# A transformer block with two mixture-of-experts FFNs: routing weights broadcast by DMA instead of by TensorE, and the FFN blocks in another order

## The diff under test

The combine weights are no longer spread by TensorE. VectorE writes them once, unsplit; TensorE transposes them near the end of the chunk before, ScalarE copies 64 rows to SBUF, and a DMA writes them to a buffer in DRAM, from where eight DMAs read them back, each row to 64 partitions (`cw`). VectorE now multiplies the up product by silu in place in PSUM, and the result by `cw`. The shared block goes first in a chunk, the gate product of a block is issued ahead of the up product of the block before it, the up product alternates between three banks instead of two, and the low part of x is made on GpSimd from `xt_sb` instead of on VectorE. The copy of the selection matrix to SBUF and its rounding go. The routing steps have a new order, with the sum of the weights taken from `top`. The core of the diff:

```diff
-            for t in range(TILES):
-                sp.dma_start(sel_raw[t * TS:(t + 1) * TS, :], pair_sel[0:TS, :]).then_inc(sel_loaded, 16)
+            zeros = pair_sel[TS, 0:EXPERTS * TILES].partition_broadcast(P)
+            sp.dma_start(combine[:, EXPERTS:TS, :].rearrange("p e t -> p (e t)"), zeros).then_inc(combine_padded, 16)
...
+            def spread_weights(f):
+
+                sp.wait_ge(cwt_ready, f + 1)
+                if f >= 2:
+
+                    for g in range(PAIRS // 2):
+                        sp.wait_ge(cw_loaded[g], 32 * (f - 1))
+                sp.dma_start(combine_rows[f % 2].rearrange("e (t n) -> (e t) n", t=TILES), cwt[:]).then_inc(cw_written, 16)
+                sp.wait_ge(cw_written, 16 * (f + 1))
+                rows = combine_rows[f % 2].rearrange("(j h) n -> h j n", h=2)
+                for g in range(PAIRS // 2):
+                    pairs = slice(2 * g, 2 * g + 2)
+                    if f >= 1:
+
+                        sp.wait_ge(gated_done, (f - 1) * BLOCKS + (2 * g + 2 + 1 + Q_CREDIT))
+                    for h in range(2):
+                        sp.dma_start(cw[h * M:(h + 1) * M, pairs, :], rows[h, pairs].partition_broadcast(M)
+                                     ).then_inc(cw_loaded[g], 16)
...
+            for f in range(CHUNKS + 1):
+                spread_weights(f)
+            for c in range(CHUNKS):
+                if c >= 1:
+                    store(c - 1)
+                if c + 1 < CHUNKS:
+                    spread_weights(CHUNKS + c + 1)
+            store(CHUNKS - 1)
...
+                def x_lo_part(f, c):
+                    cols = ds(c * CT, CT)
+                    pool.wait_ge(xhi_ready, f + 1)
+                    nc.gpsimd.tensor_tensor(x_lo[:, cols], xt_sb[:], x_hi[:, cols].bitcast(F32),
+                                            ALU.subtract).then_inc(xlo_ready, 1)
...
+                        if j == 5 and nxt2:
+                            x_lo_part(c + f0 + 2, c + 2)
...
-            def combine_copy(f, c):
+            def weights_copy(f):
                 act.wait_ge(combine_tok_t, f + 1)
-                if isinstance(f, int) and f == 0:
-
-                    act.wait_ge(const_step, ROUTE_CONSTS)
-                for t in range(TILES):
-                    rows = slice(t * TS, (t + 1) * TS)
-                    last = copy(combine_t[rows, t * P:(t + 1) * P], T0[rows, 0:P])
-                last.then_inc(combine_t_ready, 1)
+                if not isinstance(f, int) or f > 0:
+
+                    act.wait_ge(cw_written, 16 * f)
+                copy(cwt[:], T0[0:EXPERTS * TILES, 0:P]).then_inc(cwt_ready, 1)
...
                         act.wait_ge(g_ready, n0 + (j + 1))
-                        if j < PAIRS:
-
-                            act.wait_ge(s_used, m0 + (j + 1 - 4 + S_CREDIT))
-                            nc.scalar.activation(silu_g[:, j % 4], pG[:, j % 2], ACT.Silu).then_inc(silu_done, 1)
+                        if j == 0:
+
+                            act.wait_ge(gated_done, n0 + (1 - BLOCKS + Q_CREDIT))
+                            nc.scalar.activation(silu_s[:], pG[:, 0], ACT.Silu).then_inc(silu_done, 1)
                         else:
-                            act.wait_ge(gated_done, n0 + (j + 1 - BLOCKS + Q_CREDIT))
-                            nc.scalar.activation(silu_s[:], T0[:], ACT.Silu).then_inc(silu_done, 1)
-                        if j == 0 and not prev:
-                            combine_copy(f, c)
+                            if j == 1 and not prev and f0 == 0:
+
+                                act.wait_ge(w_lo_ready[1], 1)
+                            act.wait_ge(s_used, m0 + (j - 4 + S_CREDIT))
+                            nc.scalar.activation(silu_g[:, (j - 1) % 4], pG[:, j % 2], ACT.Silu).then_inc(silu_done, 1)
+                        if j == 2 and not prev:
+                            weights_copy(f)
+                            ln_apply(c + (ln0 + 2), (c + 2) * CT, c + shift0(f0))
                         if j == 6 and nxt2:
                             scores(f + 2)
+                        if j == 7 and nxt:
+                            weights_copy(f + 1)
                         if j >= 1:
                             hi_part(n0 + (j - 1), j - 1)
                         elif prev:
...
-                nc.vector.scalar_tensor_tensor(combine[:], kept[:], SCALE, per_tile(w_sum[:]), ALU.mult,
-                                               ALU.mult).then_inc(weights_ready, 1)
-
-            def route_split(f, steps):
-
-                dve.wait_ge(weights_ready, f + 1)
                 if not isinstance(f, int) or f > 0:
 
                     dve.wait_ge(combine_tok_t, f)
-                nc.vector.tensor_copy(combine_s[:, :, 0:EXPERTS], combine[:]).then_inc(combine_hi_ready, 1)
-                dve.wait_ge(combine_hi_ready, f + 1)
-                tt(combine_s[:, :, EXPERTS:2 * EXPERTS], combine[:], combine_s[:, :, 0:EXPERTS].bitcast(F32),
-                   ALU.subtract).then_inc(combine_ready, 1)
+                nc.vector.scalar_tensor_tensor(combine[:, 0:EXPERTS].rearrange("p e t -> p t e"), kept[:], SCALE,
+                                               per_tile(w_sum[:]), ALU.mult, ALU.mult).then_inc(combine_ready, 1)
...
                     for j in range(BLOCKS):
-                        if j < PAIRS:
-
-                            dve.wait_ge(silu_done, n0 + (j + 1 + SILU_CREDIT))
-                            dve.wait_ge(c_ready, m0 + (j + 1))
-                            dve.wait_ge(gated_done, n0 + (j + 1 - 2 + Q_CREDIT))
-                            tt(weighted[:, j % 2], pC[:], silu_g[:, j % 4], ALU.mult).then_inc(s_used, 1)
+                        up = UP_BANKS[j % 3]
+                        if j == 0 and not prev and f0 == 0:
+
+                            dve.wait_ge(w_lo_ready[2], 1)
+                        dve.wait_ge(silu_done, n0 + (j + 1 + SILU_CREDIT))
+                        dve.wait_ge(u_ready, n0 + (j + 1))
+                        if j == 0:
+                            factor = silu_s[:]
+                        else:
+                            tt(up, up, silu_g[:, (j - 1) % 4], ALU.mult).then_inc(s_used, 1)
+                            dve.wait_ge(s_used, m0 + (j + S_CREDIT))
+                            dve.wait_ge(cw_loaded[(j - 1) // 2], 32 * f + 32)
+                            factor = cw[:, j - 1]
+
+                        dve.wait_ge(gated_lo_done, n0 + (j + 1 - 3 + QL_CREDIT))
+                        tt(gated[:, j % 3], up, factor, ALU.mult).then_inc(gated_done, 1)
                         if j == 0 and nxt and not prev:
                             route_scores(f + 1)
-                        up = pU[:, j % 2]
-                        if j < PAIRS:
-                            dve.wait_ge(s_used, m0 + (j + 1 + S_CREDIT))
-                            factor = weighted[:, j % 2]
-                        else:
-                            dve.wait_ge(silu_done, n0 + (j + 1 + SILU_CREDIT))
-                            factor = silu_s[:]
-                        dve.wait_ge(u_ready, n0 + (j + 1))
-
-                        dve.wait_ge(gated_lo_done, n0 + (j + 1 - 3 + QL_CREDIT))
-                        tt(gated[:, j % 3], up, factor, ALU.mult).then_inc(gated_done, 1)
                         if j == 0 and not prev:
                             if f0 == 0:
...
                         if nxt:
-                            if j == 1:
+                            if j == 0:
                                 route_pairs(f + 1, steps)
                                 route_group_sum(f + 1, steps)
-                            if j == 2:
+                            if j == 1:
                                 route_compare(f + 1, steps)
                                 route_equal(f + 1, steps)
-                            if j == 3:
+                            if j == 2:
                                 route_rank(f + 1, steps)
                                 route_masked(f + 1, steps)
+                            if j == 3:
                                 route_top(f + 1, steps)
+                                route_sum(f + 1, steps)
+                                route_guard(f + 1, steps)
                             if j == 4:
+                                route_inverse(f + 1, steps)
                                 route_others(f + 1, steps)
                             if j == 5:
                                 route_kept(f + 1, steps)
-                                route_sum(f + 1, steps)
-                            if j == 6:
-                                route_guard(f + 1, steps)
-                                route_inverse(f + 1, steps)
                                 route_weights(f + 1, steps)
-                            if j == 7:
-                                route_split(f + 1, steps)
-                        if j == 4 and nxt2:
-                            x_lo_part(f + 2, c + 2)
```

(157 more changed lines are left out.)

## The computation

```python
x = x + 0.5 * ffn(layernorm(x))
x = x + attention(layernorm(x))
x = x + 0.5 * ffn(layernorm(x))

def ffn(x):                                    # x: 4096 x 128
    scores = sigmoid(x @ gate_kernel)          # 4096 x 16
    # 2 best of 4 groups of experts, then the 4 best experts; weights to sum 2.5
    combine = route(scores, gate_bias)         # 4096 x 16, four entries a row
    g = einsum('nh,ehm->enm', x, w_gate)       # 16 experts, m = 64
    u = einsum('nh,ehm->enm', x, w_up)
    y_e = einsum('enm,emh->enh', silu(g) * u, w_down)
    y = einsum('ne,enh->nh', combine, y_e)
    return y + (silu(x @ sw_gate) * (x @ sw_up)) @ sw_down   # shared, 128 wide
```

## Baseline

| what | value |
|---|---|
| median of the runs | 586.07 us (583.39 to 586.58) |
| profiled execution, its own time | 587.58 us |
| span of its profile | 585.8 us |
| TensorE busy (PE) | 530.6 us, 91% |
| VectorE busy (DVE) | 414.0 us, 71% |
| ScalarE busy (ACT) | 404.4 us, 69% |
| GpSimd busy (POOL) | 253.5 us, 43% |

### Profiler output for the unedited kernel

The page is one execution under the profiler, slowest core; times in us unless marked ns, Lnnn a source line. Parts: engine busy times, 40 slices in busy tenths (PEclk is TensorE's granted clock), DMA queues, the critical chain, the costliest instruction groups (busy, mean ns, idle before and its releaser), DMA issues.

```text
span 585.8 us, 11872 instructions
## 1 busy us (share of the span) xinstructions
PE 530.6 (91%) x3280; PEld 404.4 (69%) x3280; DVE 414.0 (71%) x1251; ACT 404.4 (69%) x821; POOL 253.5 (43%) x287
## 2 busy tenths in 40 slices
PE   1399999999999786999999999959999999999996
PEld 0277777777778564767676767636777777777884
DVE  2787887887967743566666666557797887886853
ACT  3558777786675535788888888846678668776553
POOL 2355475564655532121222222113556465465554
PEclk9999999999999979899999999977999999999999
DMA  6310000000000000000000000000000000000001
GB/s 194 99 35 1 2 0 0 0 0 0 1 0 2 1 0 1 1 2 1 0 0 0 0 0 2 3 0 2 1 20 1 18 0 18 18 0 18 20 0 36
DMA packets 5934, 7.22 MB, mean 12 GB/s; under 512 B 904, under 2 KB 5392, under 8 KB 5904
## 3 DMA queue, kind: packets, MB, share of 16 engines
q1 hardware_dynamic: 5472, 5.10, 2.9%
q10 hardware_dynamic: 432, 1.77, 0.9%
HBM read 4.77 MB, written 2.10 MB: 12 GB/s over the span
## 4 chain that ended last, share of the span: by engine, by line
PE 49%; ACT 7%; DVE 4%; issue 3%; ACTq 0%; POOL 0%; POOLq 0%; DVEq 0%
PE T L1313 4%; PE T L1306 4%; PE pU L1361 3%; PE pG L1347 3%; PE pU L1382 3%; PE pU L1143 3%; PE pG L1143 2%; PE pC L1238 2%; PE pU L1145 2%; PE pU L1144 2%; PE pG L1145 2%; PE pG L1144 2%; PE pY L1143 2%; PE pY L1144 2%; PE pY L1145 2%
## 5 line engine op out<-in xcount | busy, mean ns | idle before, releaser
L428 POOL TENSOR_TENSOR gated_lo<-gated,gated_hi 128x512 fp32r<-128x512 f32 x144 | 185.6, 1293 | 146.7 <-ACT gated_hi L500 146.7
L582 ACT ACTIVATE silu_g<-pG 128x512 f32<-128x512 f32 x128 | 76.4, 597 | 88.0 <-PE pG L1145 85.7
L896 DVE TENSOR_TENSOR weighted<-pC,silu_g 128x512 f32<-128x512 f32 x128 | 88.3, 690 | 66.5 <-ACT silu_g L582 33.3
L500 ACT ACTIVATE gated_hi<-gated 128x512 fp32r<-128x512 f32 x144 | 90.0, 625 | 12.4 <-DVE gated L909 12.2
L909 DVE TENSOR_TENSOR gated<-pU,weighted 128x512 f32<-128x512 f32 x128 | 88.5, 691 | 6.8 <-DVE weighted L896 3.1
L1143 PE MATMUL pU<-x_hi,w_hi 128*128 (+1 forms) x144 | 59.2, 411 | 3.1 <-DVE gated L909 3.1
L1143 PE MATMUL pY<-gated_hi,w_hi 128*128 128x512 f32 x144 | 56.9, 395 | 2.0 <-POOL gated_lo L428 2.0
L1145 PE MATMUL pU<-x_hi,w_lo 128*128 (+1 forms) x144 | 57.7, 401 | 0.0
L1144 PE MATMUL pU<-x_lo,w_hi 128*128 (+1 forms) x144 | 57.6, 400 | 0.0
L1143 PE MATMUL pG<-x_hi,w_hi 128*128 (+1 forms) x128 | 57.3, 448 | 0.0
L1145 PE MATMUL pY<-gated_hi,w_lo 128*128 128x512 f32 x144 | 56.4, 392 | 0.0
(11 more groups left out here) (152 smaller groups left out, 1087.0 us busy)
## 6 DMA issues: line engine op xcount, KB each, us to landing
X<-x_dram SPq DMA_DIRECT2D x8, 256.0 KB, 2.8
out_dram<-X SPq DMA_DIRECT2D x8, 256.0 KB, 2.1
exp_k<-wall_dram ACTq DMA_DIRECT2D x1, 576.0 KB, 5.4
silu_g<-wall_dram ACTq DMA_DIRECT2D x1, 576.0 KB, 7.3
gated<-wall_dram ACTq DMA_DIRECT2D x1, 576.0 KB, 10.5
sel_raw<-pair_sel_dram SPq DMA_DIRECT2D x4, 128.0 KB, 8.2
wqkv_sb<-wqkv_dram SPq DMA_DIRECT2D x1, 192.0 KB, 2.8
rf_raw<-rft_dram SPq DMA_DIRECT2D x12, 2.0 KB
```

The lines of the kernel that those rows point to most:

```text
L428: nc.gpsimd.tensor_tensor(gated_lo[:, j % 3], gated[:, j % 3], gated_hi[:, j % 3].bitcast(F32), ALU.subtract).then_inc(gated_lo_done, 1)
L500: return nc.scalar.activation(o, i, ACT.Copy)
L582: nc.scalar.activation(silu_g[:, j % 4], pG[:, j % 2], ACT.Silu).then_inc(silu_done, 1)
L896: tt(weighted[:, j % 2], pC[:], silu_g[:, j % 4], ALU.mult).then_inc(s_used, 1)
```

## A guess before measuring

The prediction took TensorE's instruction stream and its few waits to bound the FFN stages. Its terms summed as 586 - 44 + 12 = 554 us, taken as 551 us with some startup work gone; range 538 to 565 us.

## Measured

Faster: a run takes 3.7% less time than it did.

The kernel after takes 563.22 us (median, 561.08 to 566.22) against 586.18 us: 0.9625 of the time, 95% interval 0.9583 to 0.9666. By this ratio it is some 22 us less; the two medians are 23.0 us apart. 35 were forecast; the range of 538 to 565 us holds it near its upper end.

A forecast was written before the change was run, and what follows sets the result against it.

The forecast's parts named there:

- The select products: TensorE's stream in the FFN stages: removing 128 products 0.23 us apart saves 29 us, all on the path.
- Two waits per chunk: TensorE in FFN chunks: logits' wait for low x, 8 us; combine-weight transpose and up product, about 7 us; both go.
- Bursts of routing on VectorE: Inside FFN chunks: VectorE's routing between its two dependent products stalls TensorE now and then, giving back 4 us.
- The two FFN starts: At each FFN's start nothing hides the weights' DRAM write and broadcast read, about 2.8 us each; 4 us allowed per start.
- Startup work: At kernel start: the selection matrix's load and copy go, taking the forecast from 554 to 551 us.

## Looking back

### Why the prediction had the direction and the range right and its centre 12 us too low

The main cause of the gain is that TensorE's stream lost the 128 select products, in an order in which nothing else holds TensorE inside the loop. With 128 passes of the same length put back into the new order the kernel took 592.5 us instead of 563.2: 29 us, their full price of 0.23 us each. Neither half does this alone. The old order without 112 of the select products took 574.6 us, only 10.5 less, because TensorE then waited 0.55 and 0.70 us a chunk for VectorE's low part of x, ahead of the logits, and its combine weights; before, these waits were 0 and 0.25 us. The new order with the passes put back is 1.3% slower than the kernel before.

Point by point:

- **The select products cost 29 us, all on the path.** Right in the new order (29 us measured), but not for the reason given. That TensorE was busy for 48.96 of 50 us did not prove that its stream alone set the pace: in the old order the price was 10.5 us for seven eighths of the products. What VectorE makes for TensorE came just in time.
- **Two waits per chunk are worth 15 us.** This is the term that was mis-sized most: about 7 us measured. With the passes put back the chunk's period is 22.52 us against 23.03 before, 0.5 us in each of some 14 chunks. The 7 us forecast for the transpose of the combine weights and the up product behind it are about that. The 8 us forecast for the logits, which waited for the low part of x, were not there: the forecast took 0.68 us from the second FFN's first chunk and counted it 12 times. In the kernel before only the first chunk of each FFN shows such a wait; in the other ten the logits start 0.32 or 0.33 us behind the pass before them, as they do after the change. One of the ten, in the timeline of the kernel before:

```profile
111.99 0.40 PE L1145 MATMUL pY<-gated_hi,w_lo 128*128 128x512 f32 x1
112.32 0.42 PE L1158 MATMUL T<-xt_sb,gk 128*32 128x128 f32 x8
```

- **Bursts of routing on VectorE stall TensorE, 4 us.** They don't in the loop: TensorE is busy for 50.00 of 50 us at full clock, with VectorE at 44.61. But it is close. With the low part of x put back on VectorE, and the logits waiting for it, the kernel took 575.6 us, 12 more; so about half of the gain hangs on moving that one operation to GpSimd.
- **The two FFN starts cost 4 us each.** Too small: 8 us allowed, 12 measured. With the first chunk's weights read early from elsewhere the kernel took 550.5 us. The forecast counted a write and a read at 2.8 us each and, ahead of them, only other loads on the queue. In both FFNs the weights stood ready for 5 us until their transpose's turn in TensorE's order; with the transpose two blocks earlier, and all DMAs kept, the kernel took 553.7 us, and its two starts were 7.2 us shorter. The first pair of reads took 5.2 us: of the second FFN's first eight loads of 256 KB the first landed 4.0 us after its issue and the eighth 7.5. That the later ones take longer goes with their being under way together; why even the first takes more than 2.7 us was not tested, and its form (each row to 64 partitions) differs from that of the loads of `X`. And TensorE's idle times of 4.8 and 5.5 us in the two FFNs were followed by passes 0.43 us apart instead of 0.23, in the second FFN at a granted clock of 0.50.
- **Startup work saves 3 us.** The first gate product started at 24.89 us instead of 25.28, 0.4 us.
- **Not in the forecast: the way into attention.** From the last down product of the first FFN to the first gate product of the second, the profile has 173.4 us against 170.9. In the first 7 us of it the granted clock was 0.61, where before it was 1.00. With the transpose ahead the clock there was 1.00 and the stretch 171.2 us; with the weights read early, with the low part of x back on VectorE and with the passes put back it was 173.4 us. So these 2.5 us go with where the clock falls; what sets that place was not tested.

The terms as measured, 29 + 7 - 12 - 2.5, give 21.5 us of gain, against 22. Most misses went one way: 8 us too much gain from the waits, 4 too little cost at the starts, 3 for the startup work and 2.5 for the way into attention. Only the 4 us allowed for bursts, which didn't come, went the other way, and the range held because it was wide enough.

On the clock, the Trainium skill ("TensorE: Matmul & The Clock Gate", Part 1) states that the array runs at 1.2 GHz when cold and at 2.4 GHz when warm, and that passes of 512 columns then start 426.7 ns or 215.7 ns apart. This trace agrees for the cold array (0.43 us at a granted clock of 0.50) and is a little longer for the warm one (0.23 us at 1.00).

On the loads, the Trainium skill ("DMA: Bandwidth & Descriptors", Anatomy of one DMA — SWDGE (gpsimd) path) has a fit, made on DMAs issued from GpSimd, of about 2.0 us plus the bytes at 436 GB/s, by which 256 KB take an estimated 2.6 us. The loads of `X`, issued from SyncE one at a time, are near it with 2.7 us; the broadcast reads, queued eight deep, took 5.7, and for them the measurement decides.

### What to carry to other kernels

Work taken from the busiest engine pays in full only if nothing else holds that engine; leave the work out in the old order first, and if less comes back than it costs, the waits that appear are the next change. A path through DRAM that is hidden in a loop is bare at the loop's start: count there from when the data are ready, with the place of each step in its engine's order, and look at what the idle time does to the clock. Take the price of a wait from a chunk inside the loop, not from the first one.

### What the runs showed of the hardware that was not expected

Eight loads of 256 KB, issued within 5.1 us, moved at 161 and 228 GB/s in two stretches of 4 us and landed 4.0 to 7.5 us after their issue, where a load of that size by itself took 2.7. In a stretch with 108 GB/s of such traffic TensorE was still busy for 50.00 of 50 us. A VectorE product that reads and writes the same PSUM tile took 0.70 us, the same as one from PSUM to SBUF at 0.69 us.
